# Row transposes and means of x placed over the sort's turns, and weight splitting moved behind the sort, in a fused graph and expert kernel on one core

### Which function is being tuned?

```python
def reference(x, src, dst, ...):                  # x (6250, 256) f32, 100000 edges sorted by dst
    x = x + gnn(_layernorm(x), src, dst, W1, b1, W2, b2)
    x = x + ffn(_layernorm(x)[None], Wr, br, W1, b1, ..., Wo, bo)[0]
    return x

def gnn(x, edge_row, edge_col, W1, b1, W2, b2):
    agg = segment_sum(x[edge_col], edge_row, num_segments=6250)
    return ((agg + x) @ W1 + b1) @ W2 + b2

def ffn(x, Wr, br, W1, ...):                      # 8 experts, 256 wide, every row through all of them
    w = softmax(mean(x, axis=0) @ Wr + br)
    h = relu(bn(x @ W1[e] + b1[e])); h = relu(bn(h @ W2[e] + b2[e]))
    return sum over e of w[e] * (h @ Wo[e] + bo[e])
```

### What does the change do?

Of the 25 pairs only 12 (`XHALF`) are transposed and their means taken by TensorE before the sort's first turn. The other 13 are transposed inside the sort, eight after turn 1B, one after 2A, four after 2B, through one PSUM bank (`PL`); their sums are made by ScalarE (Copy with `accum_out`). ScalarE's order changes: 16 counts first instead of 28, the others in between; squares of the first 24 bins ahead, those of the other 25 in threes between the first projections. Projections start with 3A instead of 2B and end in 7A. No weights are split inside the sort; all 25 pieces are split behind it, odd ones by TensorE and ScalarE, even ones by VectorE. Staging has eight places instead of four, but places 4 to 7 lie where the selection's masks are, so their first loads wait for the last selection product.

```diff
+        def stage(n):
+            return (wst1 if n % 8 >= 4 else wst)[:, n % 4, :, :]
+        def turned(n):
+            bank_ = PT[:, n % 2, :] if n < XHALF else PL[:].rearrange("p a d -> p (a d)")
+            return bank_.rearrange("p (k r) -> p k r", k=KD)
         def by_pe(n):
-            return n < W_FIRST or (n - W_FIRST) % 2 == 1
+            return n % 2 == 1
...
             def load_weights(pieces):
                 for n in pieces:
-                    if n >= 4:
-                        sp.wait_ge(s["whi_ready"], n - 3)
...
+                    if 4 <= n < 8:
+                        sp.wait_ge(s["sched_pe"], 6 + NBLK)
+                    if n >= 8:
+                        sp.wait_ge(s["whi_ready"], n - 7)
...
             load_x(0)
+            load_weights(range(W_EARLY, NW))
             load_x(1)
-            load_weights(range(W_EARLY, NW))
...
+            def summed(n):
+                for t in twos(n):
+                    if t > 2 * XHALF:
+                        act.wait_ge(s["sum_done"], t - 2 * XHALF)
+                    nc.scalar.activation(junk2[:, 0, :], acc[:, t, :], ACT.Copy,
+                                         accum_out=sums[:, t:t + 1]).then_inc(s["sum_done"], 1)
-            count(COUNTS[0])
...
+            count(16)
+            for n in range(XHALF):
+                x_transposed(n)
+                count(1 if n % 3 == 2 else 2)
...
-            squares(range(20))
+            squares(range(16))
...
+            squares(range(16, 2 * XHALF))
...
+            count(4)
+            for n in range(XHALF, TWOS):
+                x_transposed(n)
+                summed(n)
+                if n == XHALF + 3:
+                    act.wait_ge(s["prep_pe"], 3)
+                    prep(nc.scalar.activation(W12[:], PN[:], ACT.Copy))
+                if n == 19:
+                    count(6)
+                if n == 20:
+                    count(4)
...
             for n in range(TWOS):
+                if n == XHALF:
+                    act.wait_ge(s["xrs_ready"], 2)
                 projected(n)
                 if n:
                     projected_low(n - 1)
-                count(COUNTS[2])
...
+                if n < 9:
+                    squares(itertools.islice(rest_squares, 3))
+                if n == 8:
+                    act.wait_ge(s["x_squared"], BINS)
+                    nc.scalar.activation(xsd[:, 2 * XHALF:], sqs[:, 2 * XHALF:], ACT.Sqrt, bias=epsln[:],
+                                         scale=1.0 / D).then_inc(s["xsd_ready"], 1)
...
+                    if XRS_AT.get(j) == d:
+                        part = slice(0, 2 * XHALF) if j == 2 else slice(2 * XHALF, BINS)
+                        dve.wait_ge(s["xsd_ready"], j // 2)
+                        V.reciprocal(xrs[:, part], xsd[:, part]).then_inc(s["xrs_ready"], 1)
...
-            for n in range(TWOS):
-                if n + 1 < TWOS:
+            for n in range(XHALF):
+                if n + 1 < XHALF:
                     x_turned(n + 1)
                 x_means(n)
...
                 if j == 2:
+                    x_turned(20)
+                if j == 3:
                     bn_turned()
-                    pe.wait_ge(s["prep_act"], KH + 4)
-                    project(0)
...
                 if j == 1:
                     centre()
+                    for n in range(XHALF, 20):
+                        x_turned(n)
+                if j == 2:
+                    for n in range(21, TWOS):
+                        x_turned(n)
+                    pe.wait_ge(s["prep_act"], KH + 4)
+                    project(0)
...
-XRS_AT = 8
-COUNTS = (28, 1, 1)
-PRO_AT = {"bias": 5, "rows": 8, "shift": 9, "y_T": 10, "y_low": 11}
+XRS_AT = {2: 8, 4: 6}
+PRO_AT = {"bias": 8, "rows": 8, "shift": 9, "y_T": 10, "y_low": 11}
...
-W_FIRST = 6
+XHALF = 12
...
-W_AT, w_all = shares([(7, "A", 5), (7, "B", 1)])
-XN_AT, xn_all = shares([(2, "B", 3), (3, "A", 1), (3, "B", 4), (4, "A", 1), (4, "B", 4), (5, "A", 2), (5, "B", 3),
-                        (6, "A", 1), (6, "S", 3), (6, "B", 3)])
+XN_AT, xn_all = shares([(3, "A", 1), (3, "B", 4), (4, "A", 1), (4, "B", 4), (5, "A", 2), (5, "B", 3),
+                        (6, "A", 1), (6, "S", 2), (6, "B", 4), (7, "A", 3)])
```

More of the change, by code:

```diff
@@ L208, in build @@
         cnt = sb("cnt", [P, BINS + 1], F32)
+        sums = sb("sums", [P, BINS], F32)
+        junk2 = sb("junk2", [P, 2, D], F16)
         nmean = sb("nmean", [P, BINS], F32)
@@ L258, in build @@
         srcs = yt32[:, 1024:1024 + NENT]
-        x2junk = junk[:, 0:D]
         h132 = h1[:].rearrange("p a b k n -> p (a b k n)").bitcast(F32)
@@ L269, in build @@
         b1b = yt32[:, 1024:1024 + KH * P].rearrange("p (c n) -> p c n", c=KH)
+        wst1 = h132.rearrange("p (s k n) -> p s k n", s=4, k=KD)
         wsp32 = [w[:].rearrange("p e k h d -> p (e k h d)").bitcast(F32) for w in wsp]
@@ L284, in build @@
             "edges_in", "x_in", "gnnw_in", "small_in", "consts", "keys", "sorted_step", "turned", "diag",
-            "srcf_ready", "counted", "xT_done", "xT_sb", "x_summed", "nmean_ready", "x_squared", "var_ready", "xsd_ready",
+            "srcf_ready", "counted", "xT_done", "xT_sb", "x_summed", "sum_done", "nmean_ready", "x_squared", "var_ready", "xsd_ready",
             "xrs_ready", "x_stored", "proj_done", "acc_set", "xnhi_ready", "xnd_done", "wd_done", "xnlo_ready", "wlo_dve", "nst_stored0", "nst_stored1",
@@ L293, in build @@
             "y3_added", "out0", "out1", "ord_ready", "mem0")}
-        wst_in = [sem(f"wst_in{i}") for i in range(4)]
+        wst_in = [sem(f"wst_in{i}") for i in range(8)]
         gat = [sem(f"gathered{i}") for i in range(SLOTS)]
@@ L337, in rest @@
             i = place_by_pe(n) - 1
-            return (PT if n < W_FIRST else PA)[:, i % 2, :].rearrange("p (a d) -> p a d", a=2)
+            return PA[:, i % 2, :].rearrange("p (a d) -> p a d", a=2)
         def twos(n):
@@ L391, in load_weights @@
                     w, width, _, _ = piece(n)
-                    if n >= 4:
-                        sp.wait_ge(s["whi_ready"], n - 3)
-                        if by_pe(n - 4):
-                            sp.wait_ge(s["wlo_ready"], place_by_pe(n - 4))
-                        else:
-                            sp.wait_ge(s["wlo_dve"], place_by_dve(n - 4))
-                    sp.dma_start(wst[:, n % 4, :, 0:width], w).then_inc(wst_in[n % 4], 16)
+                    if 4 <= n < 8:
+                        sp.wait_ge(s["sched_pe"], 6 + NBLK)
+                    if n >= 8:
+                        sp.wait_ge(s["whi_ready"], n - 7)
+                        if by_pe(n - 8):
+                            sp.wait_ge(s["wlo_ready"], place_by_pe(n - 8))
+                        else:
+                            sp.wait_ge(s["wlo_dve"], place_by_dve(n - 8))
+                    sp.dma_start(stage(n)[:, :, 0:width], w).then_inc(wst_in[n % 8], 16)
             load_weights(range(4))
@@ L529, in x_transposed @@
                 r = len(twos(n)) * P
-                nc.scalar.activation(xT(n), PT[:, n % 2, :].rearrange("p (k r) -> p k r", k=KD)[:, :, 0:r],
-                                     ACT.Copy).then_inc(s["xT_sb"], 1)
+                nc.scalar.activation(xT(n), turned(n)[:, :, 0:r], ACT.Copy).then_inc(s["xT_sb"], 1)
             def prep(ins):
@@ L539, in squares @@
                         act.wait_ge(s["x_squared"], t)
-                    nc.scalar.activation(x2junk, acc[:, t, :], ACT.Square, bias=nmean[:, t:t + 1],
+                    nc.scalar.activation(junk2[:, 1, :], acc[:, t, :], ACT.Square, bias=nmean[:, t:t + 1],
                                          accum_out=sqs[:, t:t + 1]).then_inc(s["x_squared"], 1)
@@ L562, in weight_high @@
                 _, width, hi, _ = piece(n)
-                act.wait_ge(wst_in[n % 4], 16 * (n // 4 + 1))
-                nc.scalar.activation(hi, wst[:, n % 4, :, 0:width], ACT.Copy, scale=WS).then_inc(s["whi_ready"], 1)
+                act.wait_ge(wst_in[n % 8], 16 * (n // 8 + 1))
+                nc.scalar.activation(hi, stage(n)[:, :, 0:width], ACT.Copy, scale=WS).then_inc(s["whi_ready"], 1)
             def weight_low(n):
@@ L569, in weight_low @@
                 nc.scalar.activation(lo, rest(n)[:, :, 0:width], ACT.Copy).then_inc(s["wlo_ready"], 1)
-            count(COUNTS[0])
+            def summed(n):
[8 more added lines that the diff above has]
+                count(1 if n % 3 == 2 else 2)
+            act.wait_ge(s["x_summed"], 1)
+            nc.scalar.activation(nmean[:, 0:2 * XHALF], PL[:, 0, 0:2 * XHALF], ACT.Copy).then_inc(s["nmean_ready"], 1)
             act.wait_ge(s["small_in"], 16 * 16)
-            for l in range(2):
-                nc.scalar.activation(prw[:, l, 0, :], prm[:, 5 * l + 4, :], ACT.Sqrt,
-                                     bias=epsbn[0:2 * EX, :]).then_inc(s["bn_sqrt"], 1)
             for c in range(KH):
                 prep(nc.scalar.activation(b1b[:, c, :], ones[:], ACT.Copy, scale=b1c[:, c:c + 1]))
```

(94 more changed lines are left out.)

### What did one profiled run look like?

How to read it: one execution, slowest core, us unless ns; L and a number is a source line. 1 busy time by engine, 2 the same in 40 slices (tenths; PEclk the granted TensorE clock), 3 DMA queues, 4 the chain that set the end, 5 groups by cost and what they waited for, 6 DMA issues and landing times.

```text
span 1427.8 us, 26191 instructions
## 1 busy us (share of the span) xinstructions
PE 1240.2 (87%) x8354; PEld 840.5 (59%) x8354; DVE 1189.5 (83%) x3467; ACT 872.2 (61%) x1575; POOL 808.2 (57%) x864
## 2 busy tenths in 40 slices
PE   0896887856879887899999999999999999999996
PEld 0895555525656554565666656666665656666665
DVE  9917898867878888889898988999898898988764
ACT  8547754246656555556665665666656566676887
POOL 2100000277777777777777777777777777777000
PEclk9999999998999999999999999999999999999999
DMA  9400111263434343343434334343443434334000
GB/s 287 157 0 1 59 60 63 69 213 107 120 107 123 107 130 104 111 128 106 135 105 131 110 104 137 104 138 104 120 121 106 136 104 135 105 114 122 22 6 16
DMA packets 82235, 150.87 MB, mean 106 GB/s; under 512 B 16855, under 2 KB 55034, under 8 KB 82100
## 3 DMA queue, kind: packets, MB, share of 16 engines
q0 software_dynamic: 39840, 108.84, 26.7%
q1 hardware_dynamic: 42260, 40.36, 8.9%
HBM read 129.87 MB, written 19.27 MB: 104 GB/s over the span
## 4 chain that ended last, share of the span: by engine, by line
PE 32%; POOL 20%; issue 9%; DMA 7%; DVE 5%; ACT 2%; DVEq 1%; ACTq 0%
POOL gbuf L506 20%; PE PB L1485 9%; DMA gbuf<-xn_hilo,dsti 7%; PE PA L1469 7%; PE PL L1503 3%; PE PT L1503 3%; PE PN L1503 3%; DVE acc L994 2%; PE PT L1418 1%; PE PL L1418 1%; PE PN L1418 1%; DVE xt L1113 1%; PE PT L1419 1%; PE PL L1419 1%; PE PN L1419 1%
## 5 line engine op out<-in xcount | busy, mean ns | idle before, releaser
L506 POOL DMA_INDIRECT gbuf<-xn_hilo,dsti x830 | 793.7, 956 | 487.5 <-DVE dsti L935 234.9
L1469 PE MATMUL PA<-yT,wsplit 128*128 128x512 f16 (+3 forms) x1440 | 292.6, 342 | 1.7 <-DVE h L1090 1.7
L1485 PE MATMUL PB<-h,wsplit 128*128 128x512 f16 (+3 forms) x1440 | 292.5, 341 | 0.0
L665 ACT ACTIVATE h<-PB,bnt,bns 128x512 f16<-128x512 f32 (+3 forms) x240 | 167.7, 699 | 189.7 <-PE PB L1485 189.0
L654 ACT ACTIVATE h<-PA,bnt,bns 128x512 f16<-128x512 f32 (+3 forms) x240 | 167.6, 699 | 180.8 <-PE PA L1469 180.5
L1469 PEld LDWEIGHTS PA<-yT,wsplit 128*128 128x128 f16 x1440 | 133.7, 99 | 92.2 <-issue 2.7
L1485 PEld LDWEIGHTS PB<-h,wsplit 128*128 128x128 f16 x1440 | 134.5, 98 | 88.6 <-issue 1.9
L925 DVE TENSOR_SCALAR onehot<-iota_row,srel 128x128 f16<-128x128 f16 x830 | 182.7, 278 | 0.0
L1096 DVE TENSOR_TENSOR h<-PB,h 128x512 f16<-128x512 f32 (+3 forms) x240 | 140.9, 589 | 48.3 <-ACT PB L666 47.5
L655 ACT ACTIVATE PA<-PA,bnt,bns 128x512 f32<-128x512 f32 (+3 forms) x240 | 160.0, 666 | 0.0
L666 ACT ACTIVATE PB<-PB,bnt,bns 128x512 f32<-128x512 f32 (+3 forms) x240 | 159.7, 665 | 0.0
(11 more groups left out here) (244 smaller groups left out, 1887.8 us busy)
## 6 DMA issues: line engine op xcount, KB each, us to landing
gbuf<-xn_hilo,dsti POOLq DMA_INDIRECT x830, 2.8
xt<-x_whole_bins SPq DMA_DIRECT2D x49, 128.0 KB
out<-xt SPq DMA_DIRECT2D x49, 128.0 KB, 2.5
acc<-in_x SPq DMA_DIRECT2D x4, 1536.0 KB
x_whole_bins<-acc SPq DMA_DIRECT2D x4, 1536.0 KB, 11.9
xn_hilo<-xt SPq DMA_DIRECT2D x24, 256.0 KB, 2.1
h<-in_L_ffn_W SPq DMA_DIRECT2D x16, 256.0 KB, 3.8
h<-in_L_ffn_Wo SPq DMA_DIRECT2D x8, 256.0 KB, 3.1
```

Source lines behind the costliest of these rows:

```text
L506: pool.indirect_dma_start(gbuf[:, k % SLOTS, :], None, xn_dram, bass.IndirectOffsetOnAxis(dsti[:, k:k + 1], 0)).then_inc(gat[k % SLOTS], 16)
L665: nc.scalar.activation(h2[:, e % 2, 0, h, 0:w], PB[:, h, 0:w], ACT.Relu, bias=sh, scale=sc)
L1469: last = T_.matmul(PA[:, h, 0:w], wsp[0][:, e, k, wp, h * P:(h + 1) * P], yT[:, g % 2, yp, k, 0:w], start=n == 0, stop=n == 5)
L1485: last = T_.matmul(PB[:, h, 0:w], wsp[1][:, e, k, wp, h * P:(h + 1) * P], h1[:, e % 2, yp, k, 0:w], start=n == 0, stop=n == 5)
```

### How long did it take before?

| what | us |
|---|---|
| median of three runs | 1431.38 (1430.51 to 1431.95) |
| the profiled execution's own time | 1429.69 |
| its span | 1427.8 |
| TensorE busy in the span | 1240.2 (87%) |
| VectorE busy | 1189.5 (83%) |
| ScalarE busy | 872.2 (61%) |
| GpSimd busy (gathers) | 808.2 (57%) |

### What happened to the run time?

The kernel now needs 2.6% less time.

The changed kernel takes 1394.5 us (median of 8, 1392.99 to 1396.68) against 1432.29 us (8 runs) of the kernel before on the same chip: a ratio of 0.9738 (95% interval 0.9727 to 0.9748), 2.6% faster, 37.8 us between the medians. The forecast was 1407 us with a range down to 1395: the direction was right and the size too small, by 12.5 us. The profiled execution took 1393.83 us, with a span of 1392.0 us.

The account below looks back on a forecast made before the run. VectorE's sort was taken to set the pace until the first gather, with the loop behind it unchanged and shifting whole. Terms -35 + 5 + 6 = -24 us gave 1407 us, 8 times in 10 between 1395 and 1419.

Parts of the forecast that it names:

- About 35 us won at the first turn: Before the sort's first turn: keys ready at 78 us, the turn then costing a little over 1 us, about 35 us won.
- the two causes named: Before the first turn: 13 pairs leave TensorE's stretch; ScalarE's 16 counts first, not 28, no longer hold TensorE back 12.63 us.
- 5 us given back inside the sort: Between first turn and first gather: moved pairs and squares lose 5 us, so the first gather starts near 245 us.
- delay turn 3A by 2 us: In the sort: the last four moved pairs wait for ten counts of over 0.95 us, delaying 3A by 2 us.
- The squares between the projections: Levels 3 and 4: three squares replace one count per projection, some 0.9 us more a pair, 3 to 5 us of waiting.
- 6 us lost with the weights: Behind the first gather: six more weight pieces loaded and split beside the gathers cost 6 us more.
- one piece a pair for each engine: Weight splitting behind the first gather: eight places keep loads in flight, but one piece a pair for each of two engines costs time.

### Why the prediction fell short

**The main cause.** The gain is VectorE's wait before the sort's first turn, which fell from 36.57 to 0.65 us. The turn came 35.9 us earlier, the first gather 35.1, the last gather 35.2, the end of the span 35.8. With the sort part of the change alone the kernel took 1397.28 us, 35.2 less than the kernel before; with the weight part alone 1430.78, 1.7 less.

**About 35 us won at the first turn: right.** The forecast let twelve pairs end near 60 us and the weight products near 73; it was 57 and 68 us, before the keys, so the keys set the turn as forecast. Of the two causes named, the move of the pairs does most: with the new order of the counts alone the turn came 6.4 us earlier, with the moved pairs but 28 counts first 33.5 us earlier. The two overlap, because from 78 us on the keys set the turn. The first figure is less than the order can give: in that kernel the bias rows still stood ahead, and the chain of pairs started at 35.1 us, against 29.0 in the changed kernel.

**5 us given back inside the sort: wrong in the first part, right in the second, and incomplete.** From first turn to first gather it took 160.5 us before and 161.3 after, 0.8 us more and not 5.

- The moved pairs were to delay turn 3A by 2 us. The turn came 2.0 us earlier, counted from the first turn. The forecast took 2.2 us a moved pair and put the last of eight at 104 us, 2 us after VectorE would want turn 2A. The trace has the eight starting 1.3 to 1.4 us apart at first and 1.8 to 1.9 later, and TensorE at the turn's products at 95.32 us, 3.75 us before VectorE took the first half at 99.07 behind its batch-norm rows, without waiting. With all transposes, copies and sums of the moved pairs left out the first gather came at 240.26 us, no earlier than with them (239.92).
- The squares between the projections were to cost 3 to 5 us in levels 3 and 4. From turn 3A to turn 5A the changed kernel needs 3.6 us more, 2.9 of them VectorE's wait for the square roots of the last 25 bins, which ScalarE takes behind these squares. This part held.
- What the change takes away was not counted. The projections left turn 2B, and two in place of three stand before turn 6B: the waits for 3A and 6B fell from 2.83 and 3.66 us to 0.97 and 0.77.
- One cost was not foreseen: behind the last turn TensorE's clock was at half, so that filler products (below) overran and held up the last product ahead of the first gather. VectorE's wait for it grew by 2.3 us.

The step that failed is adding the moved work's time to a path that had room for it, and counting the waits that the change brings without those that it removes.

The room is narrow, though: with the 28 counts first the same moved pairs brought TensorE to turn 2A 8.7 us later, turns 2A and 3A each waited over 4 us, and the first gather came 10.8 us later; the kernel took 1404.54 us. The order of the counts is worth more by this than by the first turn.

**6 us lost with the weights: wrong twice.** First in size: the first expert layer stood 50.0 us behind the first gather before and 43.8 after, though six more pieces had to be split there. The forecast took one piece a pair for each engine as a cost, but with four places it was the loads that set the pace: with four places in the changed kernel twelve loads behind the sort took 21.0 us to issue in place of 14.0, the next eight 12.9 in place of 6.4, and the last piece was rounded 17.2 us later. Second, and more important, in effect: the term was added to the end, where it does not belong. GpSimd issues 830 gathers at 1.25 us, 1045.3 us from first to last in both kernels (1043.6 to 1046.2 in the variants in which the ring never filled), and TensorE had 51 us idle in 885 to catch up. With the sort part of the change alone and the weights as before the expert layers began 12.0 us later than in the changed kernel and the span was only 3.3 us longer, 3.0 of which the first gather brought. What the weight part did give the end, it gave in the sort: those 3.0 us, because five of the pieces no longer stand with the projections before turn 7B. The Trainium skill, GPSIMD Engine Reference, section Common operations, lists indirect transfers among what GpSimd issues from its own queue; the trace agrees, each gather stands there for 0.95 us.

There is a limit to this indifference. With four staging places the first expert layer began 60.2 us behind the first gather, the 18 slots ran full, the gathers waited 6.2 us, and the kernel took 1400.1 us. Eight places are therefore worth 4 to 6 us here, not by bringing the expert layers forward but by keeping the gathers unbroken.

**The sum.** Forecast: -35 at the first turn, + 5 in the sort, + 6 with the weights, -24 in all. Measured at the same points: -35.9 + 0.8 + 0 = -35.1 at the first gather, and a span 35.8 us shorter. Of the 12 us between forecast and span, 6 are the weight term, 4 the term of the sort, 1 the first turn, and 0.6 lie behind the last gather. The medians differ by 37.8 us, 2 more than the spans, because the profiled execution of the kernel before (1429.69 us) lies 2.6 us below its median and that of the changed kernel (1393.83) 0.7 below; single runs spread over 3 to 4 us.

### What carries over to other kernels?

Before adding a lost microsecond to the end, ask which chain carries it there: here a queue of gathers of fixed length and pace started at one event, and only that start and a full ring could move the end. Work that stands before the first step of a serial stage costs its full time, and the same work put between steps costs only what outgrows their gaps; but measure how much room is left, for here turn 2A's products 8.7 us later made the first gather 10.8 us later. Count the waits that a change removes as well as those that it brings. When a stage's load is split into many pieces, count how many are in flight before charging the engines that process them.

### What did the runs show of the hardware that was not expected?

**TensorE's clock fell in the roomier sort: harmless at the second turn, 2.3 us at the end of it.** The granted clock was 1.00 in the changed kernel's window from 84 to 90 us and 0.50 from 90 to 96, that is the 2.4 and then the 1.2 GHz level, after TensorE had been busy for 2.62 of 6 us with its short groups of transposes:

```profile
84.00:90.00 6.00, 2.62 (x16) 1.00 0.01 1
90.00:96.00 6.00, 3.82 (x16) 0.50 0.00 0
```

Four transposes then took 1.11 us in place of 0.66, which is why the last moved pairs took 1.8 us. The kernel before stood at 1.00 from 40 to 120 us, in the dense stretch that the change removed, but fell later in its sort too (0.50 from 250 to 256 us). From 100 to 120 us the changed kernel was at 0.65, and no turn there waited more than 1 us.

At the end of the sort it did matter. TensorE was busy for 3.57 us from 222 to 228 and for 1.31 us from 228 to 231, and from 231 to 236 us the clock was 0.50, the 1.2 GHz level. The program issues filler there, ten f32 products whose result nothing reads, ahead of the product that the first gather waits for. The filler took 4.61 us at 0.50, against 2.47 us in the kernel before at 1.00. The last keys were ready at 234.41 us, the filler ended behind 236 us, and VectorE waited 2.76 us in place of 0.46. Three variants of the changed kernel (four places, no moved work, 28 counts first) show 4.6 us of filler and a wait of 2.6 to 2.8 too. With the six weight pieces back in turns 7A and 7B TensorE was busy for 7.97 of the 9 us from 228 to 237, stood at 1.00, took 2.47 us for the filler and kept VectorE waiting for 0.46. No run left out the filler or changed the clock alone, so what its removal there would give, and what it would do to the clock of the next products, stays open.

**More loads in flight land later each and sooner together.** A weight load of 256 KB landed 3.9 us (first 16) and 3.5 us (the next 8) after its issue with four places in the changed kernel, and 5.4 and 5.7 us with eight; yet the eight `Wo` loads were issued within 6.4 us in place of 12.9. The Trainium skill, DMA: Bandwidth & Descriptors, section Anatomy of one DMA, fits about 2.0 us plus bytes over 436e3 for one transfer issued from GpSimd, an estimate of 2.6 us for this size, and puts the fixed part down to waiting for completion. These loads are issued from SyncE beside the gathers and took longer each. That more of them at once help fits a cost made of waiting, but no run here shows what the time of one load is made of.
